# Graph network kernel on eight cores: stacked attention operands in 6 loads per four heads in place of 16, and a new order

### Which function is being tuned?

```python
# x: 16 x 512 x 128 f32; adj: 16 x 512 x 512, symmetric, 0 or 1. L = layernorm without gain
def L0(x, adj):                       # attention, 8 heads of 16, then a feed-forward of 512
    allowed = (adj > 0) | (adj.T > 0) | eye
    q, k, v = split(x @ Wqkv.T + bqkv)
    scores = where(allowed, (q / 4) @ k.T, -inf)          # per head
    x = layernorm(x + (softmax(scores) @ v) @ Wo.T + bo, ln1_g, ln1_b)
    return layernorm(x + relu(x @ W1.T + b1) @ W2.T + b2, ln2_g, ln2_b)
def L1(x, adj):                       # 4 relations: masks adj == 1 .. 4
    return sum((adj == r + 1) @ x @ weight[r] for r in range(4)) + bias
def L2(x, adj):                       # graph attention, one head of 128
    e = leaky_relu(x@W@a1 [:, None] + x@W@a2 [None, :], 0.2)
    return softmax(where(adj > 0, e, -9e15)) @ (x @ W)
def L3(x, adj): ...                   # graph attention, 4 heads of 32, adj == 1
for layer in (L0, L1, L2, L3):
    x = L(x + layer(x, adj))
```

### Which lines change?

Each group of four heads is loaded in six transfers, all on the sync queue. For each of the three parts of the queries one transfer repeats the part 3, 3 or 2 times, and one brings as many parts of the keys; the order of the rows inside the stack becomes dimension-major on both sides alike. GpSimd no longer loads any of the stack; it waits until the first stack has landed, and then issues the two adjacency loads of the second graph. The load of the first graph's transposed adjacency no longer waits for the last stack. `x` of each graph is loaded behind that graph's stacks, where both were loaded behind the first. The needs from which the order is planned are changed, and `STARTS` and `ENGINES` are new.

```diff
-DEEP = 4
+DEEP, SCORE_BANKS = 4, 3
...
-    last_score, last_mask = None, None
+    last_score, last_mask, masked0 = None, None, []
...
-            biased = [add("bias0", b, 0, add("adj_sum", b, 0, ("residual0", 1, 0)))] * C
+            biased = [add("bias0", b, 0, add("adj_sum", b, 0))] * C
...
-            last_score = add("score", b, tile, last_score, ("qk_lo", b, 1) if b and t == 0 else None, *selected)
+            bank = masked0[-SCORE_BANKS] if len(masked0) >= SCORE_BANKS else None
+            loaded = ("qk_lo", b, 1) if not selected and tile[2] % G0 == 0 else None
+            last_score = add("score", b, tile, last_score, bank, loaded, *selected)
             last_mask = add("mask", b, tile, last_score, last_mask, biased[tile[3]])
+            masked0.append(last_mask)
...
-            add("rel_masks", b, r, None if b else ("load_adjT", b, 0), ...
+            add("rel_masks", b, r, ("rel_masks", b, r - 1) if r else None, None if b else ("load_adjT", b, 0), ...
...
 STARTS = [
...
-SHARED = 10
+STACK_LOADS = 2 * len(set(Q_PARTS))
...
-        def load_stack(engine, b, heads, products, loaded):
-
-            for n in products:
-                side, k = divmod(n, PRODUCTS)
-                part = (Q_PARTS, K_PARTS)[side][k]
-                engine.dma_start(stack[b][k * DH:(k + 1) * DH, side, heads], parts_d[b, side, part, :, heads])\
+        def load_stack(engine, b, heads, loaded):
+
+            row = 0
+            for part in sorted(set(Q_PARTS)):
+                n = Q_PARTS.count(part)
+                rows = slice(row * DH, (row + n) * DH)
+                engine.dma_start(stack[b][rows, 0, heads],
+                                 parts_d[b, 0, part, :, heads].unsqueeze(1).broadcast_to([DH, n, G0, N])).then_inc(loaded, 16)
+                engine.dma_start(stack[b][rows, 1, heads], parts_d[b, 1, 0:n, :, heads].rearrange("k d h i -> d k h i"))\
                     .then_inc(loaded, 16)
+                row += n
 
         def stack_ready(b, group):
 
-            return stack_loaded[b][group], 16 * (2 * PRODUCTS if b else SHARED)
+            return stack_loaded[b][group], 16 * STACK_LOADS
...
                 for heads, loaded in zip(STACK_HEADS[b], stack_loaded[b]):
-                    load_stack(sp, b, heads, range(2 * PRODUCTS if b else SHARED), loaded)
+                    load_stack(sp, b, heads, loaded)
                 if b == 0:
                     sp.dma_start(more_s[:], more_w).then_inc(more_loaded, 16)
-                    for k in range(BATCH):
-                        sp.dma_start(x_s[k][:], x[k].rearrange("(c p) d -> p c d", p=P)).then_inc(x_loaded[k], 16)
+                sp.dma_start(x_s[b][:], x[b].rearrange("(c p) d -> p c d", p=P)).then_inc(x_loaded[b], 16)
...
-            pool.wait_ge(parts_stored[0], 16 * 2 * 3)
-            load_stack(pool, 0, STACK_HEADS[0][0], range(SHARED, 2 * PRODUCTS), stack_shared)
+            pool.wait_ge(*stack_ready(0, 0))
             load_adj(adj_s[1], adj[1], adj_loaded[1])
             load_adj(adjT_s[1], adjT[1], adjT_loaded[1])
...
             def load_adjT_step(b, _n):
-                pool.wait_ge(*stack_ready(1, 1))
                 load_adj(adjT_s[b], adjT[b], adjT_loaded[b])
...
-                    if b == 0:
-                        pe.wait_ge(stack_shared, 16 * (2 * PRODUCTS - SHARED))
```

More of the change, by code:

```diff
@@ L175, in all_needs @@
         for r in range(R):
-            add("rel_masks", b, r, None if b else ("load_adjT", b, 0), ("rel", 0, (r, PARTS - 1)) if b else ("score", 0, (0, *head_block(T0 - 1))), ("stats", b, (1, 0)))
+            add("rel_masks", b, r, ("rel_masks", b, r - 1) if r else None, None if b else ("load_adjT", b, 0), ("rel", 0, (r, PARTS - 1)) if b else ("score", 0, (0, *head_block(T0 - 1))), ("stats", b, (1, 0)))
         for r in range(R):
@@ L359 @@
 STARTS = [
[56 rows of a table removed]
[58 rows of a table added]
 ]
 ENGINES = (
-    "ggtvtvtvtvtsvsvtsvsvtstststststststvvtvtvtvstvtvststvststvststtvststvststvststvstststvstvtvststvstvt"
-    "vststtvststvststvststvstvttvststvstvtvstvtvstststvststvstvtvststvstvtstvststvststvststvstvttvststvst"
-    "stvstvtvstststvtstvvvgvgtststvttvvvgvvgvgsvsvtvtstvvvgvgtststvttvvvgvvgvgsvsvvvvvttttttsttttttsttttt"
-    "tsttttttsttvvgvttvvgvvgtststststvsststvgvvsststvgvvsststvgvvsststvgvtstvtstvtstststsvsstvvsstvvsstsv"
-    "sstststvgvvsstsvsstvvsstvvsstvtstvgvvsstsvsstsvsstvvsstvtstvgvvsstsvsstsvsstsvsstvtstvgvggvtsvsvtsvs"
-    "vtvtvststvstvtvstvtvststtvststvststvststvstststvststvststvststvststtvststvststvststvstststvststvstst"
-    "vststvststtvststvststvststvstststvststvststvstvtvststtvstvtvstvtvststvstststvtstvvvgvgtstststtvvvgvv"
-    "gvgsvsvtvtstvvvgvgtstststtvvvgvvgvgsvsvvvvvttttttvttttttvttttttvttttttvttvvgvttvvgvvtstvtststvsststv"
-    "gvvsststvgvvsststvgvvsststvgvtstvtstvttttsvsstvvsstvvsstvvsstvtstvgvvsstvvsstvvsstvvsstvtstvgvvsstsv"
+    "ggtvtvtvtvtsvsvtsvsvtststvtstststvtsvtvtvtvststvststvststvststtvststvststvstvtvstststvststvstvtvstst"
+    "vststtvstvtvststvstvtvststtvststvstvtvstvtvstststvststvststvstvtvstststvststvststvstvtvstvttvststvst"
+    "stvststvstststvtstvvvgvgtstststtvvvgvvgvgsvsvtvtstvvvgvgtstststtvvvgvvgvgsvsvvvvvttttttsttttttvttttt"
+    "tvttttttvttvvgvttvvgvvgtstvtststvsststvgvvsststvgvvsststvgvvsststvgvtstvtstvtstststsvsstvvsstvvsstvv"
+    "sstststvgvvsstsvsstvvsstvvsstststvgvvsstsvsstsvsstvvsstststvgvvsstsvsstsvsstvvsstvtstvgvggvtsvsvtsvs"
+    "vtvtvststvstvtvststvstvttvststvststvstvtvstvtstvststvststvststvststtvststvststvststvstststvststvstvt"
+    "vststvststtvstvtvststvststvstvtstvststvstvtvststvstvttvstvtvststvstvtvstststvtstvvvgvgtststvttvvvgvv"
+    "gvgsvsvtvtstvvvgvgtstststtvvvgvvgvgsvsvvvvvttttttvttttttvttttttvttttttvttvvgvttvvgvvtstvtststvsstvtv"
+    "gvvsststvgvvsststvgvvsststvgvtstvtstvttttsvsstvvsstvvsstvvsstvtstvgvvsstvvsstvvsstvvsstvtstvgvvsstvv"
     "sstvvsstvvsstvtstvgvvsstvvsstvvsstsvsstststvgv"
@@ L558, in build @@
         mid_ready, lo_ready = sems("mid_ready"), sems("lo_ready")
-        parts_stored, stack_shared = sems("parts_stored"), sem("stack_shared")
+        parts_stored = sems("parts_stored")
         stack_loaded = [[sem(f"stack_loaded{b}_{k}") for k in range(len(heads))] for b, heads in enumerate(STACK_HEADS)]
```

### What does the profiler show before the change?

One profiled execution on the slowest core, in us unless ns is written; L12 is line 12 of the kernel. 1 busy time (PEld: TensorE's weight loads), 2 busy tenths in 40 slices (PEclk: granted clock), 3 DMA queues, 4 the chain that ended last, 5 costly groups with the idle time before them and its releaser, 6 DMA issues.

```text
span 206.1 us, 5317 instructions; the slowest of 8 cores (203.8 to 206.1 us)
## 1 busy us (share of the span) xinstructions
PE 181.5 (88%) x1785; PEld 134.7 (65%) x1805; DVE 174.9 (85%) x528; ACT 163.9 (80%) x341; POOL 49.6 (24%) x81
## 2 busy tenths in 40 slices
PE   6899969999999999999999899999998988555970
PEld 2447647777778878764797788545876767434750
DVE  7458969899999899988565899999899888899694
ACT  4768969999989997984626794189999989999940
POOL 8126000992112033112011424420020152002022
PEclk9999999999999999999999999999999999999698
DMA  5949999588956000000000000000000000000011
GB/s 122 187 138 128 126 206 262 107 127 102 142 171 101 0 5 5 0 5 0 0 3 0 0 3 2 0 0 5 0 3 2 0 3 13 13 2 5 0 28 51
DMA packets 8458, 10.64 MB, mean 52 GB/s; under 512 B 1296, under 2 KB 7184, under 8 KB 8432
## 3 DMA queue, kind: packets, MB, share of 16 engines
q1 hardware_dynamic: 5712, 7.02, 15.9%
q0 software_dynamic: 2432, 2.89, 10.8%
q10 hardware_dynamic: 288, 0.39, 0.6%
HBM read 10.30 MB, written 2.10 MB: 60 GB/s over the span
## 4 chain that ended last, share of the span: by engine, by line
PE 41%; DVE 27%; issue 11%; ACT 9%; DMA 8%; SPq 2%; DVEq 0%; POOL 0%; ACTq 0%
PE tr_ps L846 13%; DVE masked L1318 8%; PE acc_ps L859 6%; PE work_ps L973 5%; DMA stack<-parts_d 5%; PE work_ps L953 5%; ACT masked L1180 3%; DVE probsT L1324 3%; ACT probs L1123 3%; DMA xT_s<-xT_in 2%; PE scores_ps L890 2%; SPq L607 2%; PE work_ps L942 2%; DVE stats L1358 2%; DVE stats L1349 1%
## 5 line engine op out<-in xcount | busy, mean ns | idle before, releaser
L846 PE MATMUL tr_ps<-ident,probs 128*128 128x128 f32 x416 | 63.5, 279 | 10.1 <-ACT probs L1123 4.9
L846 PEld LDWEIGHTS tr_ps<-ident,probs 128*128 128x128 f32 x416 | 48.0, 142 | 23.3 <-ACT probs L1123 11.6
L1128 ACT ACTIVATE probsT<-tr_ps 128x512 f32<-128x512 f32 x68 | 39.5, 594 | 12.5 <-PE tr_ps L846 12.3
L1118 ACT ACTIVATE probs<-masked,negmax 128x512 f32<-128x512 f32 x64 | 43.7, 723 | 0.1
L1318 DVE CUSTOM_DVE_ANT_0 masked<-scores_ps,bias 128x512 f32<-128x512 f32 x51 | 34.5, 685 | 4.4 <-PE scores_ps L890 3.3
L1324 DVE COPY probsT<-tr_ps 128x512 f32<-128x512 f32 x36 | 24.5, 687 | 6.8 <-PE tr_ps L846 6.6
L1123 ACT ACTIVATE probs<-masked 128x512 f32<-128x512 f32 x40 | 28.6, 716 | 0.9
L730 POOL TENSOR_TENSOR rstd<-mv,half_neg 128x2 f32<-128x2 f32 x16 | 11.2, 701 | 74.3 <-DVE mv L1352 74.3
L973 PE MATMUL work_ps<-stack,y_parts 128*128 128x512 bf16 x91 | 22.8, 379 | 0.5 <-ACT y_parts L1167 0.3
L1180 ACT ACTIVATE masked<-masked,st 128x513 f32<-128x513 f32 x32 | 21.9, 715 | 0.2 <-DVE masked L1318 0.2
L737 POOL TENSOR_TENSOR rstd<-mv,half_neg 128x1 f32<-128x1 f32 x16 | 10.3, 650 | 47.0 <-DVE mv L1360 47.0
(11 more groups left out here) (207 smaller groups left out, 323.5 us busy)
## 6 DMA issues: line engine op xcount, KB each, us to landing
stack<-parts_d SPq DMA_DIRECT2D x42, 64.0 KB, 3.6
parts_d<-scratch SPq DMA_DIRECT2D x12, 128.0 KB, 4.0
adj_s<-adj_in POOLq DMA_DIRECT2D x2, 512.0 KB, 11.0
adjT_s<-adjT_in POOLq DMA_DIRECT2D x2, 512.0 KB, 12.6
rest_s<-rest_w_in SPq DMA_DIRECT2D x1, 901.0 KB, 6.1
more_s<-more_w_in SPq DMA_DIRECT2D x1, 578.0 KB, 12.2
x_s<-x_in SPq DMA_DIRECT2D x2, 256.0 KB, 15.2
out<-x_s SPq DMA_DIRECT2D x8, 64.0 KB, 1.6
```

The lines of the kernel that those rows point to most:

```text
L846: ins = nc.tensor.transpose(tr[t % 2][:, c * P:(c + 1) * P], probs[:, t % DEEP, c * P:(c + 1) * P], ident[:])
L1118: nc.scalar.activation(probs[:, t % DEEP, :], masked[:, t % DEEP, 0:N], ACT.Exp, bias=negmax[:, t:t + 1], scale=-1.0).then_inc(exp_done, 1)
L1128: nc.scalar.activation(probsT[:, t % TURNED_DEEP], chunks(tr[t % 2]), ACT.Copy).then_inc(evac_act, 1)
```

### How long did it take before?

| what | value |
|---|---|
| time, median of 3 (range) | 209.56 us (208.04 to 209.88) |
| profiled execution | 208.25 us; span 206.1 us on the slowest core |
| spans of the cores | 203.8 to 206.1 us |
| TensorE matmul busy | 181.5 us (88% of the span) |
| VectorE busy | 174.9 us (85%) |
| ScalarE busy | 163.9 us (80%) |
| GpSimd busy | 49.6 us (24%) |
| DMA | 8458 packets, 10.64 MB |
| chain that ended last | PE 41%, DVE 27%, issue 11%, ACT 9%, DMA 8% |

### Did it help?

The edit cost 3.3% of the run time.

| kernel | time, median (range) | ratio to before (95% interval) |
|---|---|---|
| before | 209.08 us (208.04 to 209.88) | 1 |
| changed | 216.01 us (215.12 to 216.33) | 1.0328 (1.0267 to 1.0388) |

The kernel became slower by 6.9 us. The profiled execution took 215.85 us, its cores 206.8 to 214.0 us. The first lines are the page's busy times and DMA issues, on the slowest core.

The account below looks back on a forecast made before the run. After the wait for the first stack the chain was taken to stay on TensorE, busy 14.79 of 15.00 us, VectorE behind it. 209.56 - 1.7 = about 207.9 us; predicted 207.8 us, range 205.3 to 210.2 us.

Parts of the forecast that it names:

- complete at 20 to 22 us: First graph's stack load: landing near 20.2 us, 22 us at the latest, ahead of the need at about 26.2 us.
- TensorE's wait of 1.67 us: TensorE's idle before its first score on heads 4 to 7, at 27.85 us; said to go and to be on the path.
- the 3.6 us in which the small loads had landed in the median: Landing time assumed for the first stack's last load, in the sum 14.0 + 2.6 + 3.6 = 20.2 us.
- The fear that later adjacency loads would hold up GpSimd's adjacency sum: Second graph: sum held beyond VectorE's need at about 49 us; 5 us of slip costs 2 us net, giving 211.5 us.
- no more than a few tenths either way from the new order: Whole kernel: the new order of steps was to move the time by at most a few tenths of a us.
- a worse order: Full stages: alternative to the adjacency slip, costing 2 us net, giving 211.5 us; slower by over 1% had chance 0.13.
- No score waits for the second stack: Second graph's stack: its issues, 15.70 us before, end earlier, but this was to gain nothing as no score waits.
- 1.7 us gained: Whole kernel: the gain counted from removing TensorE's 1.67 us wait for the first graph's stack.

### Why was the prediction wrong?

**What was right, and nearly right.** The first graph's stack, which comes through DRAM, was forecast to be complete at 20 to 22 us, ahead of its first use, so that TensorE's wait of 1.67 us for it would go. The wait went on the slowest core and was at most 0.41 us on the others. The landing was later than forecast: GpSimd's first issue behind it comes at 22.69 to 25.60 us by core. The forecast took the 3.6 us in which the small loads had landed in the median; the larger ones needed 7.0 and 8.8 us. The fear that later adjacency loads would hold up GpSimd's adjacency sum did not come true: on the slowest core it began at 31.64 us, and on every core by 39.43 us, against 39.05 us before.

**The step that failed most: "no more than a few tenths either way from the new order".** The new plan, and in it above all the new sequence of steps, is the main cause of the loss. With all the changed transfers and the sequence and engines of before (four early GpSimd steps excepted), the kernel took 209.65 us, a ratio to the kernel before of 1.0034 (0.9996 to 1.0072), where the whole change took 216.01 us, 1.0328. The reverse, the transfers of before in the new sequence, took 218.70 us, though that mixture has waits of its own ahead of the first graph's feed-forward. I had named a worse order as a way to lose 2 us, at small odds, but the sum gave the new table a few tenths, although it moves every step behind the opening too.

It is the sequence more than the split between VectorE and ScalarE. The new table puts VectorE at 184 us busy in place of 175 us, which looks like the culprit. Yet the new sequence with the old choice of engines took 216.79 us (1.0333) with VectorE at 176.2 us, and the old sequence with the new choice 212.17 us (1.0094) with 182.5 us. The split is not free, but putting it back alone regained nothing.

Most of it lies behind the first 51 us of the plan: with only the steps behind that point in the new order and on the new engines the kernel took 214.98 us (1.0198), with only those ahead of it 211.38 us (1.0038). The rest of the loss, 1.3 points of ratio, comes only with both, and what makes it was not isolated. Where the later part goes can be read on cores with no wait for the second graph's stack. The lines are TensorE's timeline where it enters a stage, first of the kernel with the transfers as changed and the order of before (core 1), then of the changed kernel (core 0). The first line of each is the start of the first graph's feed-forward.

```profile
61.86 1.03 PE L946 MATMUL work_ps<-x1T,more_s 128*128 128x256 f32 x4
...
84.73 0.59 PE L977 MATMUL work_ps<-stack,y_parts 128*128 128x512 bf16 x2
...
99.98 1.05 PE L957 MATMUL work_ps<-rest_s,rel_sums 128*128 128x128 f32 x8
...
109.22 1.03 PE L946 MATMUL work_ps<-x1T,more_s 128*128 128x256 f32 x4
...
125.93 1.03 PE L977 MATMUL work_ps<-stack,y_parts 128*128 128x512 bf16 x4
...
142.75 1.05 PE L957 MATMUL work_ps<-rest_s,rel_sums 128*128 128x128 f32 x8
```

```profile
62.82 1.03 PE L946 MATMUL work_ps<-x1T,more_s 128*128 128x256 f32 x4
...
85.35 0.38 PE L977 MATMUL work_ps<-stack,y_parts 128*128 128x512 bf16 x1
...
101.53 1.06 PE L957 MATMUL work_ps<-rest_s,rel_sums 128*128 128x128 f32 x8
...
109.08 1.04 PE L946 MATMUL work_ps<-x1T,more_s 128*128 128x256 f32 x4
...
128.02 0.59 PE L977 MATMUL work_ps<-stack,y_parts 128*128 128x512 bf16 x2 [0.44 <-ACT y_parts L1166]
...
144.59 2.60 PE L957 MATMUL work_ps<-rest_s,rel_sums 128*128 128x128 f32 x20
```

The first graph's relation products (85 us to 101 us) take 16.2 us in place of 15.3; the way from there to the second graph's feed-forward is 1.7 us shorter; the feed-forward and norms of the second graph (109 us to 128 us) take 18.9 us in place of 16.7; and from the last entry to the end of the span it is 62.2 us in place of 60.6 (206.8 - 144.6 and 203.3 - 142.7). In all 144.0 us in place of 141.4 behind the feed-forward's start. This part hardly differs by core: it is 143.9 to 145.8 us on the eight cores of the changed kernel and 141.4 to 142.5 us on those of the other. A longer stage is not all loss, as the new sequence also moves work between stages. These are the stretches of the second graph's feed-forward, 16.7 and 18.9 us long, in the same two kernels; the first column behind the length is TensorE's busy time.

```profile
109.22:125.93 16.71, 15.23 (x113) 13.51 (x111) 14.01 (x52) 12.57 (x30) 5.21 (x8) 1.00 0.00 1
109.08:128.02 18.94, 16.80 (x123) 14.69 (x123) 16.71 (x60) 11.95 (x30) 5.81 (x9) 1.00 0.01 1
```

So 1.6 us of the 2.2 are more work on TensorE in this stretch, and only the sum of all stages is a loss. Which steps of the sequence make it was not found. At the very end VectorE finishes three blocks in a row, where core 1 of the other kernel had one left. This is VectorE's timeline of the changed kernel's core 0:

```profile
197.99 0.29 DVE L1484 TENSOR_TENSOR t_s<-acc_ps,rden_g 128x128 f32<-128x128 f32 x1 [0.21 <-PE gat_ps L1055]
...
199.41 0.29 DVE L1484 TENSOR_TENSOR t_s<-gat_ps,rden_g 128x128 f32<-128x128 f32 x1
...
200.84 0.29 DVE L1484 TENSOR_TENSOR t_s<-acc_ps,rden_g 128x128 f32<-128x128 f32 x1
...
202.05 1.37 DVE L1370 TENSOR_SCALAR x_s<-t_s,mv,rstd 128x128 f32<-128x128 f32 x5
```

That pile is visible, but it is not a cause by itself: with the first graph's last block put back ahead, the kernel took 215.82 us against 216.01. The likely reason is that moved work displaces other work on VectorE, which is busy for most of this stretch; that was not shown.

**"No score waits for the second stack": wrong.** What the slowest core lost on top lies here: core 7 began its first feed-forward at 68.36 us, where the slowest core before began it at 63.83 us, so 4.5 of the 7.9 us by which its span is longer are lost ahead of it. Before the change, three of the eight cores already waited for the second graph's stack, by 0.9 to 1.3 us; I read only the slowest core, which did not.

```profile
63.83 1.03 PE L942 MATMUL work_ps<-x1T,more_s 128*128 128x256 f32 x4
```

```profile
68.36 1.03 PE L946 MATMUL work_ps<-x1T,more_s 128*128 128x256 f32 x4
```

Afterwards the slowest core waited 2.88 us, since the last of its first six large loads landed 10.20 us behind its start at 42.12 us, amid six more stack loads, x, the last weights and the first graph's transposed adjacency. With that adjacency load alone back behind the stack the kernel took 213.74 us (1.0237), so it costs about 2 of the 6.9 us, a cost of the traffic under the new order; in the old order the same transfers came out even (209.65 us). The Trainium skill states in "DMA: Bandwidth & Descriptors", section "Queues, rings and completion order", that each DMA engine takes turns between the queues that have work for it. The run fits that, without showing the turns: with GpSimd's load, on another queue, out of the way, the longest wait for the sync queue's loads fell from 2.88 to 2.03 us.

**"1.7 us gained": mis-sized.** The wait for the first graph's stack had its full length on one core only. In the kernel before it was 1.67 us on core 4, 1.27 us on core 2, 0.63 us on core 5 and at most 0.37 us on the others. Core 4 was TensorE-busy for 6.24 of 8 us from 22 to 30 us, but core 0, by its row for the same stretch, was full:

```profile
22.00:30.00 8.00, 7.96 (x78) 5.61 (x78) 7.58 (x19) 7.91 (x15) 0.00 (x0) 1.00 1.11 197
```

The metric is the slowest core, and the cores differ in what they wait for later. With the transfers alone changed the gain was zero within the error (209.65 us against 209.25).

### What carries over to other kernels?

A change that comes with a new global order is two changes; price the order by itself, and run the new mechanism in the old order before judging it. Read a wait on all cores before counting it as gain: its length on the slowest core of one execution is not what its removal is worth. When several loads are merged or set free, look for the next load that is urgent: here twelve issues took 8.8 us where thirty-two had taken 15.70 us, and the last weights behind them were issued at 48.02 us, not 53.94, so that they shared the DMA engines with the stack.

### What was not expected of the hardware?

TensorE's clock fell after the wait. Core 7 of the changed kernel was TensorE-busy for 1.49 of 4 us from 48 to 52 us, and in the next 4 us the granted clock averaged 0.60 of full speed, between the levels 1.2 and 2.4 GHz; core 0, busy throughout, kept 1.00. The columns are busy PE, PEld, DVE, ACT, POOL, then the clock; the rows are of core 7.

```profile
48.00:52.00 4.00, 1.49 (x15) 1.17 (x11) 2.44 (x7) 2.64 (x6) 0.00 (x0) 0.98 1.01 224
52.00:56.00 4.00, 3.63 (x17) 2.80 (x18) 2.41 (x8) 1.28 (x3) 0.00 (x0) 0.60 1.10 231
```

The first score matmuls behind the wait took 0.61 and 0.63 us, where such a matmul took 0.38 us at full clock. What that cost can be read off the same run of instructions on core 3, which had no wait and full clock. From the second graph's first score to the next matmul into `gat_ps` TensorE took 3.35 us on core 7 (52.37 to 55.72) and 2.01 us on core 3 (49.74 to 51.75). First core 7's second line, then core 3's two:

```profile
55.72 0.38 PE L894 MATMUL gat_ps<-stack 128*128 128x512 bf16 x1
```

```profile
49.74 0.38 PE L894 MATMUL gat_ps<-stack 128*128 128x512 bf16 x1
...
51.75 0.38 PE L894 MATMUL gat_ps<-stack 128*128 128x512 bf16 x1
```

So the wait of 2.88 us for data cost this core 1.3 us more than its own length. Core 4, which waited 2.39 us, also fell, to a mean of 0.57 from 52 to 56 us.
